# Attention scores from two float32r parts, two heads in the two row halves of TensorE, with three slots and a written order of jobs

## The chip, the cores and the metric

The kernel runs on one NeuronCore of a Trainium2 chip. The metric is device time in microseconds (us). TensorE does matrix products, VectorE (DVE), ScalarE (ACT) and GpSimd (POOL) work on elements, SyncE (SP) issues DMA transfers.

## The reference

A transformer block in float32 on x of 4 batches x 1024 tokens x 128: `x = x + attention(layernorm(x))`, then `x = x + experts(layernorm(x))`. The attention has 16 heads of width 8:

```
q, k, v = per-head projections of the normed x
scores  = q k^T / sqrt(8), causal; attn = softmax(scores); out = o_proj(attn v)
```

The expert layer is a shared gated unit plus 8 gated experts of width 64, weighted by the two largest router probabilities.

## The kernel before

**Projections.** Eight chunks of 512 tokens are normed, turned and projected. q and k are split into three bf16 parts whose sum is the float32 value: the high part by ScalarE (L622), the rest by VectorE (L987), the middle part by ScalarE (L628), the low part by GpSimd (L515). The parts go to DRAM (`store_parts`, L419) and come back per group (`load_group`, L374 and L376) into `q_ext` and `k_ext`, stacked along the contraction: 72 rows hold the nine products of parts times 8, rows up to 96 are filled with constants by DMA (L357, `fixed_rows`), and rows 96 to 98 hold the negated row maximum in three parts (`load_max`, L381 and L384).

**Groups.** The 64 pairs of batch and head are taken in 16 groups of four heads. For every group the scores are computed twice. First with queries on the partitions, to find each row's maximum: TensorE fills a bank (L761), adds the causal mask by a second matmul on the diagonal tile (L765), VectorE reduces it (L1023); two halves are joined (L1029), turned by TensorE (L769), negated and split (L1038 to L1045). This runs one to two groups ahead. Then with keys on the partitions (L798), the maximum subtracted by the extra rows; ScalarE takes the exponential into `probs` (L672), GpSimd sets the part above the diagonal to zero (L574), and TensorE multiplies by the values, with a column of ones for the softmax's sum (L785): four heads side by side in four column quarters of the array, summed over the eight key tiles in banks 0 and 1, copied out by ScalarE (L646).

**Order.** TensorE works in the order that it is given. `group_order` merges the jobs "exp", "max" and "value" by planned costs. The exponential jobs cycle through three PSUM banks, the maxima through another three; each job waits until its bank's last reader is done. All batches but the last are one loop over the batch with four groups in its body; at the end of each batch the last value pieces are done before the loop turns. In the last group the places of the maxima are used for the front of the expert layer (`front`).

**The lead and the end.** Before the first group, the maxima of group 0 and part of group 1 are found (`LEAD`, 64 units). After the last group the expert layer runs through eight chunks (L905, L907, L917).

Of the kernel before, what the change touches and what calls it, by code (L numbers as in the profile page):

```python
# [17 lines left out]
F32 = mybir.dt.float32  # L18
BF16 = mybir.dt.bfloat16
ALU = mybir.AluOpType  # L20
ACT = mybir.ActivationFunctionType
AX = mybir.AxisListType
# [24 lines left out]
PARTS = 3  # L47
KS = PARTS * PARTS * DK
KPAD = 96
KFULL = KPAD + PARTS  # L50
STORES = 2
LOADS = 2 * PARTS
O_STORES = HG + 1
PIECE = BANK
MAX_COST, EXP_COST = 192, 128
VALUE_LAG = 0.05
VALUE_GAP = 0.03
# [8 lines left out]
def block_kernel(nc, x, wq, wk, wv, wo, router, eg, eu, ed, sg, su, sd, out):  # L66
    with ExitStack() as ctx:
# [7 lines left out]

        q_parts = nc.dram_tensor("q_parts", [PARTS, DK, H, TOKENS], BF16, kind="Internal").ap()
        k_parts = nc.dram_tensor("k_parts", [H, DK, PARTS, TOKENS], BF16, kind="Internal").ap()
        m_rows = nc.dram_tensor("m_rows", [2, PARTS, HG * S], BF16, kind="Internal").ap()
# [8 lines left out]
        causal = sb("causal", [P, P], BF16)  # L87
        tie_edge = sb("tie_edge", [P, TPC, E, E])
        neg_half = sb("neg_half", [P, TPC])
        fixed_rows = sb("fixed_rows", [P, 2, CH], BF16)  # L90
# [12 lines left out]
        k_ext = sb("k_ext", [P, G, HG * S], BF16)  # L103
# [3 lines left out]
        max_low = sb("max_low", [P, 2, HG, ST])  # L107
        max_high = sb("max_high", [P, 2, HG, ST])
        neg_max = sb("neg_max", [HG * ST, 2, PARTS, P], BF16)
        neg_rest = sb("neg_rest", [HG * ST, 2, P])  # L110
# [4 lines left out]
        with ExitStack() as until_experts:  # L115
            q_ext = sb("q_ext", [P, G, HG * S], BF16, until_experts)
        with ExitStack() as experts_space:
            sb("experts_space", [P, G, HG * S], BF16, experts_space)

            with ExitStack() as stage1:  # L120
# [6 lines left out]
                qk_split = sb("qk_split", [P, 2, 2, PARTS, CH], BF16, stage1)  # L127
                qk_rest = sb("qk_rest", [P, 2, 2, CH], F32, stage1)
# [36 lines left out]
        def probs(k, h, lo, hi):  # L165

            return probs_long[:, k % 2, h, lo:hi] if k < SHORT else probs_short[k - SHORT][:, h, lo - k * P:hi - k * P]

        def exp_bank(number, cols):
            return bank(2 + number % EXP_RING, cols)  # L170

        def max_bank(number):
            return 2 + EXP_RING + number % MAX_RING
# [21 lines left out]
        mid_ready = sem("mid_ready")  # L195
        split_ready = sem("split_ready")
        split_stored = [sem(f"split_stored{i}") for i in range(2)]
        fixed_set = sem("fixed_set")
        fixed_loaded = sem("fixed_loaded")
# [8 lines left out]
        neg_max_ready = sem("neg_max_ready")  # L208
# [43 lines left out]
        def tile_units(ahead, t):  # L252

            return [(ahead, h, t, part, False) for h in range(HG)
                    for part in (("low", "high") if t >= LOWER else ("high",))]

        def max_cols(t, part):

            k0 = BANK if t >= LOWER and part == "high" else 0
            return k0, BANK if part == "low" else (t + 1) * P - k0  # L260

        EARLY_UNITS = [u for t in range(EARLY) for u in tile_units(2, t)]
        TURN = HG - 1
        EARLY_UNITS[TURN] = (*EARLY_UNITS[TURN][:4], True)
        MAX_UNITS = [u for t in reversed(range(EARLY, ST)) for u in tile_units(1, t)] + EARLY_UNITS
        LEAD = [(u[0] - 2, *u[1:4], False) for u in EARLY_UNITS] + [(u[0] - 1, *u[1:]) for u in MAX_UNITS]
        TURN_AT = len(MAX_UNITS) - len(EARLY_UNITS) + TURN
        UNITS = len(MAX_UNITS)  # L270
        LEAD_N = len(LEAD)

        ALL_UNITS = LEAD_N + NG * UNITS - len(EARLY_UNITS) + 1 - UNITS
        MAX_RING = 3
        EXP_RING = 3

        def exp_spans(k):

            return [(lo, min(lo + BANK, S)) for lo in range(k * P, S, BANK)]

        def exp_number(k, h=0, i=0):

            return HG * sum(len(exp_spans(j)) for j in range(k)) + h * len(exp_spans(k)) + i

        EXPS = exp_number(ST)
        assert CPB == 2 and EXPS % EXP_RING == 0 and UNITS % MAX_RING == 0

        def value_spans(k):

            ends = range(BANK, S + 1, BANK) if k == 0 else range(PIECE, S + 1, PIECE)  # L290
            return [(max(k * P, end - ends.step), end) for end in ends if end > k * P]

        def group_order():

            order = []

            def paced(items):
                whole, at = sum(c for c, _ in items), 0  # L300
                for cost, what in items:
                    order.append((at / whole, what))
                    at += cost

            paced([(hi - lo + EXP_COST, ("exp", k, h, i)) for k in range(ST) for h in range(HG)
                   for i, (lo, hi) in enumerate(exp_spans(k))])
            paced([(max_cols(t, part)[1] + MAX_COST, ("max", i)) for i, (_, _, t, part, _) in enumerate(MAX_UNITS)])
            begin = {what[1]: at for at, what in reversed(order) if what[0] == "exp"} | {ST: 1.0}
            for k in range(ST):
                for i in range(len(value_spans(k))):  # L310
                    at = begin[k + 1] + VALUE_LAG + i * VALUE_GAP
                    order.append((at % 1, ("value", k, i, at >= 1)))
# [916 lines left out]
```

## Time and profile before

| | |
|---|---|
| median of 3 runs | 742.43 us (741.46 to 742.54) |
| profiled execution, its own time | 740.12 us |
| its span, first to last instruction | 738.4 us |
| busy share of the span: TensorE, VectorE, ScalarE, GpSimd | 92%, 74%, 58%, 29% |

A row of a timeline gives the start in us from the start of the span, the duration, the engine, the line of the kernel, the operation, what it writes and reads with sizes, and in brackets how long the engine was idle before it and which work ended that. PE is TensorE's matmuls, PEld its weight loads; A row of windows gives a stretch, its length, then busy time and instructions of PE, PEld, DVE, ACT and POOL, the clock granted to TensorE as a share of 2.4 GHz, the busy share of the 16 DMA engines and GB/s. "issue" is time in which the engine waited for nothing that the profile shows. Matmuls are pipelined: one may start before the row of the one ahead has ended.

### The profile page before, as it was taken

How to read it: one execution, taken by the hardware profiler on the slowest of the kernel's cores; microseconds unless marked ns; L12 is line 12 of the kernel's file. 1: busy time of each engine (PE TensorE's matmuls, PEld its weight loads, DVE VectorE, ACT ScalarE, POOL GpSimd, SP SyncE). 2: the span in 40 equal slices, each digit the busy share in tenths (PEclk: the TensorE clock that was granted, in tenths of full speed). 3: DMA queues.
4: the chain of work that ended last, by engine and by line, in shares of the span. 5: the costliest groups of instructions: out<-in, count | busy, mean ns of one | idle time of the engine just before them, and what ended most of it. 6: DMA issues, size and time to landing. Idle time of an engine off the chain costs nothing.

```text
span 738.4 us, 16549 instructions
## 1 busy us (share of the span) xinstructions
PE 679.2 (92%) x4436; PEld 303.4 (41%) x4436; DVE 543.1 (74%) x1248; ACT 428.0 (58%) x933; POOL 211.0 (29%) x610
## 2 busy tenths in 40 slices
PE   4676999999979999997999999989999879999998
PEld 3342333334333333432333343333333236676765
DVE  6958988887858878785787878767883238777774
ACT  2542077676746767674676767656667754445431
POOL 4542023233222323322232332313234332211110
PEclk9886599999989999998999999999998999999999
DMA  7786202020230203023030302300023101311001
GB/s 185 215 237 189 47 2 68 13 73 12 67 72 12 72 8 73 19 60 72 12 71 10 73 17 62 72 16 12 4 63 92 37 13 50 94 43 43 14 14 29
DMA packets 40967, 43.12 MB, mean 58 GB/s; under 512 B 6998, under 2 KB 28982, under 8 KB 40822
## 3 DMA queue, kind: packets, MB, share of 16 engines
q1 hardware_dynamic: 40869, 41.99, 22.4%
q8 instruction: 41, 0.67, 0.4%
q14 instruction: 57, 0.46, 0.2%
HBM read 27.07 MB, written 13.24 MB: 55 GB/s over the span
## 4 chain that ended last, share of the span: by engine, by line
PE 73%; DVE 9%; issue 6%; ACT 4%; DMA 3%; POOL 2%; SPq 2%; ACTq 0%; POOLq 0%; DVEq 0%
PE ps L785 20%; PE ps L761 19%; PE ps L798 17%; PE ps L917 4%; PE ps L905 4%; PE ps L907 3%; PE ps L765 3%; DVE max_low L1023 3%; DVE max_high L1023 3%; DMA k_parts<-qk_split 1%; PE ps L816 1%; ACT probs_short L672 1%; ACT o_sb L646 1%; POOL qk_split L515 1%; PE ps L899 1%
## 5 line engine op out<-in xcount | busy, mean ns | idle before, releaser
L672 ACT ACTIVATE probs_long<-ps 128x512 f32<-128x512 f32 (+3 forms) x640 | 298.5, 531 | 179.3 <-PE ps L798 176.8
L1023 DVE TENSOR_REDUCE max_high<-ps 128x1 f32<-128x256 f32 (+3 forms) x512 | 235.0, 484 | 68.1 <-PE ps L765 64.7
L761 PE MATMUL ps<-k_ext,q_ext 96*128 96x512 bf16 (+3 forms) x768 | 259.7, 347 | 14.4 <-DVE qk_rest L987 6.8
L798 PE MATMUL ps<-q_ext,k_ext 99*128 99x512 bf16 (+3 forms) x768 | 247.9, 334 | 16.2 <-issue 8.3
L574 POOL TENSOR_SCALAR_AFFINE_SELECT probs_long<-probs_long 128x128 f32<-128x128 f32 x384 | 112.9, 294 | 361.9 <-ACT probs_long L672 359.4
L1023 DVE TENSOR_REDUCE max_low<-ps 128x1 f32<-128x512 f32 x256 | 175.2, 684 | 30.6 <-PE ps L761 30.3
L761 PEld LDWEIGHTS ps<-k_ext,q_ext 96*128 96x128 bf16 x768 | 75.6, 98 | 178.1 <-DVE max_high L1023 97.2
L785 PE MATMUL ps<-probs_long,v_ext 128*32 128x512 f32 (+3 forms) x1280 | 147.3, 532 | 0.3 <-ACT o_sb L646 0.2
L765 PE MATMUL ps<-causal,identb 128*128 128x128 bf16 x512 | 115.7, 229 | 0.0
L798 PEld LDWEIGHTS ps<-q_ext,k_ext 99*128 99x128 bf16 x768 | 74.1, 99 | 98.3 <-ACT probs_long L672 44.3
L765 PEld LDWEIGHTS ps<-causal,identb 128*128 128x128 bf16 x512 | 52.1, 102 | 17.7 <-issue 1.7
L693 ACT ACTIVATE silu<-ps 128x512 f32<-128x512 f32 x40 | 23.9, 597 | 53.1 <-PE ps L907 53.0
L917 PEld LDWEIGHTS ps<-down_w,act 128*128 128x128 f32 x320 | 40.4, 192 | 8.5 <-issue 7.7
L785 PEld LDWEIGHTS ps<-probs_long,v_ext 128*32 128x32 f32 x1280 | 25.2, 108 | 45.2 <-issue 28.5
L917 PE MATMUL ps<-down_w,act 128*128 128x128 f32 x320 | 42.7, 276 | 0.1
L905 PE MATMUL ps<-xn_t,gate_w 128*128 128x512 f32 x80 | 41.6, 601 | 0.0
L574 POOL TENSOR_SCALAR_AFFINE_SELECT probs_short<-probs_short 128x128 f32<-128x128 f32 x128 | 35.5, 296 | 19.6 <-ACT probs_short L672 19.2
L907 PE MATMUL ps<-xn_t,up_w 128*128 128x512 f32 x80 | 40.9, 592 | 0.0
L672 ACT ACTIVATE probs_short<-ps 128x256 f32<-128x256 f32 (+1 forms) x128 | 33.6, 343 | 11.8 <-PE ps L798 11.8
L1160 DVE TENSOR_TENSOR gated<-silu,ps 128x512 f32<-128x512 f32 x32 | 22.0, 687 | 5.2 <-ACT silu L693 5.2
L1163 DVE TENSOR_TENSOR act<-gated,ps 128x512 f32<-128x512 f32 x32 | 22.0, 687 | 3.5 <-PE ps L899 0.5
L907 PEld LDWEIGHTS ps<-xn_t,up_w 128*128 128x128 f32 x80 | 15.2, 190 | 19.1 <-issue 19.1
(96 smaller groups left out, 442.3 us busy)
## 6 DMA issues: line engine op xcount, KB each, us to landing
q_ext<-q_parts SPq DMA_DIRECT2D x48, 192.0 KB
k_ext<-k_parts SPq DMA_DIRECT2D x48, 192.0 KB
q_parts<-qk_split SPq DMA_DIRECT2D x8, 384.0 KB, 4.5
k_parts<-qk_split SPq DMA_DIRECT2D x8, 384.0 KB, 4.7
x_all<-L_attn_X SPq DMA_DIRECT2D x8, 256.0 KB, 4.4
o_dram<-o_sb SPq DMA_DIRECT2D x64, 32.0 KB
o_in<-o_dram SPq DMA_DIRECT2D x8, 256.0 KB, 3.2
linv_in<-linv_dram SPq DMA_DIRECT2D x8, 256.0 KB, 3.4
```

The source lines that it names most:

```text
L574: nc.gpsimd.affine_select(out=diag, in_=diag, compare_op=ALU.is_ge, fill=0.0, base=0, pattern=[[1, P]], channel_multiplier=-1).then_inc(ma ...
L672: nc.scalar.activation(probs(k, h, lo, hi), exp_bank(number, hi - lo), ACT.Exp) \
L693: nc.scalar.activation(silu[:, (par + j) % 2, :], bank(GATE_BANK[(par + j) % 2]), ACT.Silu) \
L761: mm = nc.tensor.matmul(bank(to, n), q_ext[0:KPAD, slot, h * S + t * P:h * S + (t + 1) * P], k_ext[0:KPAD, slot, h * S + k0:h * S + k0 + n ...
L765: mm = nc.tensor.matmul(ps[:, to * BANK + n - P:to * BANK + n], identb[:], causal[:], start=False, stop=True, skip_group_check=True)
L785: mm = nc.tensor.matmul(ps[h * HW:(h + 1) * HW, lo:hi], v_ext[:, g % 2, k, h, :], probs(k, h, lo, hi), start=k == 0, stop=k == ST - 1, ski ...
L798: nc.tensor.matmul(exp_bank(number, hi - lo), k_ext[0:KFULL, g, h * S + k * P:h * S + (k + 1) * P], q_ext[0:KFULL, g, h * S + lo:h * S + h ...
L905: nc.tensor.matmul(bank(GATE_BANK[slot]), gate_w[:, j * P:(j + 1) * P], xn2_t[:, par, :], start=True, stop=True)
L907: nc.tensor.matmul(bank(UP_BANK[slot]), up_w[:, j * P:(j + 1) * P], xn2_t[:, par, :], start=True, stop=True).then_inc(gate_ready, 1)
L917: mm = nc.tensor.matmul(ps[:, to:to + P], act[:, j, t * P:(t + 1) * P], down_w[:, j, :], start=j == 0 and t == 0, stop=j == FT - 1, skip_g ...
L1023: return nc.vector.tensor_reduce(to[:, mslot, h, t:t + 1], bank(max_bank(number), max_cols(t, part)[1]), axis=AX.X, op=ALU.max)
L1160: nc.vector.tensor_tensor(gated[:, slot, :], silu[:, slot, :], up, ALU.mult).then_inc(gate_up_free, 1)
```

## The change

[...] The four products of parts take 32 rows; with padding and two rows for the maximum one head takes 64. Two heads stand in partitions 0-63 and 64-127, and each score job issues one matmul for each half, into two banks next to each other. So a job fills a slot of two banks, read by one instruction of ScalarE or VectorE; three slots are shared by both kinds of job, in a written order. The diagonal tiles of the maxima are gathered into units of their own, two tiles of four heads each. Padding rows are set by GpSimd (`set_rows`). The loop over the batches now holds groups 1, 2, 3 and the next batch's group 0, so value pieces pass from one turn to the next, and more of the front of the expert layer stands inside the last group.

```diff
-PARTS = 3
+PARTS = 2
+PAIR = 2
+ROWS = P // PAIR
 KS = PARTS * PARTS * DK
-KPAD = 96
-KFULL = KPAD + PARTS
+KFULL = ROWS
+KMAX = KFULL - PARTS
-        k_ext = sb("k_ext", [P, G, HG * S], BF16)
+        k_ext = sb("k_ext", [P, G, HG // PAIR, S], F32R)
-                qk_split = sb("qk_split", [P, 2, 2, PARTS, CH], BF16, stage1)
-                qk_rest = sb("qk_rest", [P, 2, 2, CH], F32, stage1)
+                qk_split = sb("qk_split", [P, 2, 2, PARTS, CH], F32R, stage1)
...
+        def slot_banks(slot, cols):
+            return ps[:, (2 + PAIR * slot) * BANK:(2 + PAIR * (slot + 1)) * BANK] \
+                .rearrange("p (r n) -> p r n", r=PAIR)[:, :, 0:cols]
...
+        def spans(k):
+            return [(k * P, BANK), (BANK, S)] if k < LOWER else [(k * P, S)]
+        def shared(width):
+            return [(0, 1)] if 2 * width <= BANK else [(0,), (1,)]
+        EXP_UNITS = [(k, i, pairs) for k in range(ST) for i, (lo, hi) in enumerate(spans(k)) for pairs in shared(hi - lo)]
+        LATE_UNITS = [off(7, 1, 0), off(7, 1, 1), off(7, 2, 0), off(4, 1, 0), off(6, 1, 0), off(5, 1, 1),
+                      off(5, 1, 0), diag(4), off(5, 2, 0, 1), off(7, 2, 1), off(6, 2, 0, 1), off(4, 1, 1),
+                      off(6, 1, 1), diag(6)]
+        EARLY_UNITS = [off(3, 1, 0), off(1, 1, 0, 1), off(3, 1, 1), diag(2), diag(0), off(2, 1, 0, 1)]
+        ORDER_TEXT = (
+            "M0 V5.0+ E0 M1 E1 V6.0+ M2 V7.0+ E2 M3 E3 M4 E4 V0.0 E5 M5 E6 V0.1 M6 E7 M7 E8 M8 V1.0 M9 E9 M10 "
+            "V1.1 E10 M11 V2.0 E11 M12 E12 M13 E13 M14 V2.1 E14 M15 V3.0 E15 V3.1 M16 E16 M17 E17 M18 E18 M19 "
+            "V4.0 E19 ")
+        FRONTS = {2: 0, 8: 1, 12: 2, EXPS - 1: 3}
...
             def load_max(g, n):
...
-                sp.dma_start(q_ext[KPAD:KFULL, g, :], m_rows[g % 2, :, :]).then_inc(max_loaded[g], 16)
+                for r in range(PAIR):
+                    base, half = r * ROWS, HG * S // PAIR
+                    sp.dma_start(q_ext[base + KMAX:base + KFULL, g, :, :].bitcast(F32).rearrange("p s n -> p (s n)"),
+                                 m_rows[g % 2, :, r * half:(r + 1) * half]).then_inc(max_loaded[g], 16)
...
             for c in range(CPB, NC):
                 store_parts(c, c % 2)
-                if c - CPB < 2:
-                    load_group(0, c - CPB)
-            for g in range(2, G):
+                if c == CPB:
+                    sp.wait_ge(fixed_set, PAIR)
+                    load_group(0, 0)
+            sp.wait_ge(fixed_set, 2 * PAIR)
+            for g in range(1, G):
                 load_group(0, g)
...
+            def set_rows(g):
+                for at, (ext, value) in enumerate(((q_ext, 0.0), (k_ext, 1.0))):
+                    nc.gpsimd.memset(ext[:, g:g + 2, :, :].bitcast(F32), value).then_inc(fixed_set, 1)
+                    pool.wait_ge(fixed_set, g + at + 1)
+            invert_std1(0, 0)
+            invert_std1(1, 1)
+            pool.wait_ge(rstd_ready, 2)
+            set_rows(0)
+            invert_std1(2, 0)
...
+            def score_pair(slot, col, contraction, left, right, g, s, start=True):
+                for r in range(PAIR):
+                    rows = slice(r * ROWS, r * ROWS + contraction)
+                    to = (2 + PAIR * slot + r) * BANK + col
+                    (left_of, left_at), (right_of, lo, hi) = left, right
+                    mm = nc.tensor.matmul(ps[:, to:to + hi - lo], left_of[rows, g, s, left_at * P:(left_at + 1) * P],
+                                          right_of[rows, g, s, lo:hi], start=start, stop=True, skip_group_check=True)
+                return mm
+            def max_unit(u, slot, g):
+                if u[0] == "off":
+                    _, t, pairs, _, lo, hi = u
+                    for at, s in enumerate(pairs):
+                        mm = score_pair(slot, at * (hi - lo), KMAX, (q_ext, t), (k_ext, lo, hi), g, s)
+                    return mm
+                for s in range(HG // PAIR):
+                    for t in (u[1], u[1] + 1):
+                        col = (s * 2 + t - u[1]) * P
+                        score_pair(slot, col, KMAX, (q_ext, t), (k_ext, t * P, (t + 1) * P), g, s, start=col == 0)
+                for r in range(PAIR):
+                    mm = nc.tensor.matmul(slot_banks(slot, CH)[:, r, :], identb[:],
+                                          causal[:].rearrange("p c n -> p (c n)"), start=False, stop=True,
+                                          skip_group_check=True)
+                return mm
...
+            attention(0, (0,), False)
+            with pe.Fori(0, B - 1) as b:
+                attention(b, range(1, G), False)
+                attention(b + 1, (0,), False)
+            attention(B - 1, range(1, G), True)
```

Per group the change issues 48 float32r matmuls for 20 exponential jobs and 72 for 20 maxima jobs, with 8 masks of 512 columns.

## Rows read from the trace of the kernel before

**Rows 1.** Windows: stretch, length, busy us (instructions) by engine, granted clock, DMA share, GB/s.

```profile
0.00:60.10 60.10, 35.10 (x133) 21.12 (x134) 40.09 (x123) 26.65 (x51) 29.38 (x40) 0.88 0.76 203
60.10:91.50 31.40, 29.36 (x118) 9.96 (x118) 30.32 (x69) 1.38 (x4) 2.72 (x4) 0.58 0.50 125
...
142.10:172.70 30.60, 30.25 (x228) 11.76 (x227) 24.79 (x54) 21.45 (x52) 9.61 (x33) 1.00 0.19 47
...
560.20:604.40 44.20, 36.32 (x242) 13.05 (x242) 8.83 (x31) 29.19 (x73) 18.61 (x55) 0.92 0.09 24
```

**Rows 2.** Timeline of TensorE in a steady group, score jobs.

```profile
313.30 0.38 PE L761 MATMUL ps<-k_ext,q_ext 96*128 96x512 bf16 x1
313.30 0.10 PEld L765 LDWEIGHTS ps<-causal,identb 128*128 128x128 bf16 x1
313.51 0.22 PE L765 MATMUL ps<-causal,identb 128*128 128x128 bf16 x1
...
313.57 0.38 PE L798 MATMUL ps<-q_ext,k_ext 99*128 99x512 bf16 x1
```

**Rows 3.** Timeline of TensorE around a value piece.

```profile
336.51 0.22 PE L765 MATMUL ps<-causal,identb 128*128 128x128 bf16 x1
336.66 0.16 PEld L785 LDWEIGHTS ps<-probs_long,v_ext 128*32 128x32 f32 x8 [0.21 <-issue]
336.66 1.06 PE L785 MATMUL ps<-probs_long,v_ext 128*32 128x512 f32 x8
337.66 0.34 PE L798 MATMUL ps<-q_ext,k_ext 99*128 99x384 bf16 x1
```

**Rows 4.** Timeline of VectorE: the joins of the maxima, one per group.

```profile
172.66 0.18 DVE L1029 TENSOR_TENSOR max_high<-max_high,max_low 128x16 f32<-128x16 f32 x1
...
203.25 0.18 DVE L1029 TENSOR_TENSOR max_high<-max_high,max_low 128x16 f32<-128x16 f32 x1
...
240.22 0.18 DVE L1029 TENSOR_TENSOR max_high<-max_high,max_low 128x16 f32<-128x16 f32 x1
```

**Rows 5.** Timeline of VectorE: reduces without a gap.

```profile
78.29 0.68 DVE L1023 TENSOR_REDUCE max_low<-ps 128x1 f32<-128x512 f32 x1
78.89 0.41 DVE L1023 TENSOR_REDUCE max_high<-ps 128x1 f32<-128x256 f32 x1
79.22 0.68 DVE L1023 TENSOR_REDUCE max_low<-ps 128x1 f32<-128x512 f32 x1
```

**Rows 6.** Timeline of ScalarE: exponentials without a gap.

```profile
313.49 3.05 ACT L672 ACTIVATE probs_long<-ps 128x512 f32<-128x512 f32 x6 [0.30 <-PE ps L798]
...
338.90 1.22 ACT L672 ACTIVATE probs_short<-ps 128x256 f32<-128x256 f32 x4
```

**Rows 7.** The chain that ended last: four float32 products of 128 columns.

```profile
612.69 0.89 PE ps L917 x8
```

**Rows 8.** Timeline of TensorE after the loop's turn.

```profile
347.44 0.60 PE L798 MATMUL ps<-q_ext,k_ext 99*128 99x512 bf16 x1 [4.39 <-issue]
```

**Rows 9.** Timeline of GpSimd and VectorE in the projections.

```profile
1.49 0.53 POOL L487 MEMSET widen<- 128x512 bf16 x1
...
19.40 2.81 DVE L980 TENSOR_SCALAR xn<-x_all,mv,rstd 128x128 f32 x4
19.58 2.29 POOL L515 TENSOR_TENSOR qk_split<-qk_rest,qk_split 128x512 bf16<-128x512 f32 x2 [0.30 <-ACT qk_split L628]
```

**Rows 10.** The chain that ended last, late in the projections.

```profile
45.90 9.63 DMA k_parts<-qk_split
```

**Rows 11.** DMA issues: how many, size of each, median us to landing.

```profile
q_parts<-qk_split SPq DMA_DIRECT2D x8, 384.0 KB, 4.5
...
k_ext<-fixed_rows SPq DMA_DIRECT2D x1, 864.0 KB
```

**Rows 12.** Timeline of SyncE: the maxima's way to q_ext.

```profile
334.27 0.35 SPq L381 DMA_DIRECT2D m_rows<-neg_max  x1
335.77 0.24 SPq L384 DMA_DIRECT2D q_ext<-m_rows  x1
```

More of the change, by code:

```diff
@@ L19 @@
 BF16 = mybir.dt.bfloat16
+F32R = mybir.dt.float32r
 ALU = mybir.AluOpType
@@ L250, in block_kernel @@
         LOWER = ST // 2
[L252 to L266, printed above, removed]
@@ L281, in exp_number @@
[L281 to L312, printed above, removed]
-            return [what for _, what in sorted(order, key=lambda o: o[0])]
@@ new lines, in order_of, with last_order @@
+        def order_of(text):
+            found = []
+            for word in text.split():
+                if word[0] == "V":
+                    found.append(("value", tuple(int(c) for c in word[1:].rstrip("+").split(".")), word[-1] == "+"))
+                else:
+                    found.append(({"E": "exp", "M": "max"}[word[0]], int(word[1:])))
+            return found
+        ORDER = order_of(ORDER_TEXT)
+        FRONTS = {2: 0, 8: 1, 12: 2, EXPS - 1: 3}
+        def last_order():
+            found = []
+            for what in ORDER:
+                if what[0] == "exp" and what[1] in FRONTS:
+                    found.append(("front", FRONTS[what[1]]))
+                if what[0] != "max":
+                    found.append(what)
+            return found
@@ new lines, in block_kernel @@
+        CARRIED = [what for what in ORDER if what[0] == "value" and what[2]]
+        JOBS = len(MAX_UNITS) + EXPS
+        EVEN = JOBS // SLOTS * SLOTS
+        FULL_JOBS = [(*what, at % SLOTS if at < EVEN else (at + 1) % SLOTS)
+                     for at, what in enumerate(w for w in ORDER if w[0] != "value")]
+        SHORT_JOBS = [j for j in FULL_JOBS if j[0] == "exp" or j[1] < LATE or j[1] == TURN]
+        LAST_JOBS = [("exp", e, e % 2) for e in range(EXPS)]
+        assert len(FULL_JOBS) == UNITS + EXPS
@@ L551, in split_coef @@
             def split_coef(c):
-                high, mid, low = (coef_parts[:, :, :, p] for p in range(PARTS))
+                high, mid, low = (coef_parts[:, :, :, p] for p in range(COEF_PARTS))
                 pool.wait_ge(coef_high_ready, 2 * c + 2)
@@ L654, in exp_logits, with attention @@
                 nc.scalar.activation(lg_exp[:], lg[:], ACT.Exp).then_inc(lg_exp_ready, 1)
-            def attention(b, last):
-                for g in range(G):
+            def attention(b, groups, last):
+                for g in groups:
                     n = b * G + g
@@ L892, in coef_widen @@
+            pe.wait_ge(w_t_ready, 3)
+            attention(0, (0,), False)
+            with pe.Fori(0, B - 1) as b:
+                attention(b, range(1, G), False)
+                attention(b + 1, (0,), False)
+            attention(B - 1, range(1, G), True)
+            for _, which, _ in CARRIED:
+                value_piece(NG - 1, G - 1, *which)
             def coef_widen(c, j):
@@ L1049, in max_unit @@
+            def max_unit(u, slot, at, mslot, turn_slot, group, turn=False):
                 v.wait_ge(max_scores, at + 1)
-                if scores:
-                    ins = take_max(u, number, mslot)
+                if u is not None:
+                    ins = take_max(u, slot, mslot)
                     if not turn:
```

422 lines of the change are left out of this document (206 added, 216 removed).

## The prediction

> **What bounds the kernel now.** I read the time by stage first [rows 1]. Four stages follow each other: projections and the split of q and k to 60.1 us, maxima of the first group to 91.5, sixteen groups of heads to 604.4, the expert layer to the end. The reader should see that in a steady group (142.1 to 172.7) TensorE is busy 30.25 of 30.60 us at the full 2.4 GHz (granted 1.00), while VectorE has 24.79 and ScalarE 21.45. A busy TensorE is not yet a bound, since each matmul's row holds its own latency, so I next took starts against starts. The timeline of TensorE [rows 2] shows a 512-column bf16 matmul followed 0.21 us later by the next, and a 128-column one by 0.06; a value piece (eight instructions, four heads in four column quarters) holds the engine 1.00 us for 512 columns, and comes 0.15 us after the 128-column mask before it, 0.09 more than such a mask needs: call a change between the two kinds of tiling 0.10 [rows 3]. Per group: scores for the maxima and for the exponentials, 18,432 columns each, 36,864 x 0.215/512 = 15.5 us; 32 masks x 0.06 = 1.9; values, 4,608 columns, x 1.00/512 = 9.0; 12 changes of tiling 1.2. Sum 27.6 of a period of 30.59 [rows 4]: TensorE's order is the bound, and 3.0 us per group are waits that nothing hides.
>
> The other engines, start to start [rows 5]: VectorE 0.60 us for 512 columns and 0.33 for 256, so 1.05 ns a column and 0.06 an instruction; ScalarE, the last one's own tail included, 3.05/6 = 0.51 for 512 and 1.22/4 = 0.31 for 256 [rows 6], so 0.8 ns and 0.10.
>
> **The change in a group.** Scores come as pairs: two heads in rows 0-63 and 64-127, float32r operands, one instruction each. All columns stay: 18,432 for the exponentials; for the maxima 14,336 off the diagonal and 4,096 on it, the last now in 16 pairs of 128 columns with 8 masks of 512. Stay also: the value pieces.
>
> What a float32r matmul costs, and whether two row halves run side by side, no row shows. Bounds: below, one bf16 pass for both, 0.215 us per 512-column pair [rows 2]; above, the four passes of a float32 product, eight instructions for four products of 128 columns in 0.89 us, so 0.89 for 512 columns [rows 7], one head after the other, 1.78. I take the low end: the operands come already cut into short parts, as the bf16 ones of now do, so the nearest row is their single pass; and side by side is what the trace shows of column quarters: sixteen passes of 0.21 would be 3.4 us in line and took 1.00 [rows 3].
>
> What loading its weights costs: float32 loads of 128 columns come every 0.89/8 = 0.11 us [rows 7]. Below, nothing: a load sits wholly inside a running matmul on the same rows (both start at 313.30 [rows 2]). Above, all 120 loads in line, 0.11 each. I take the two loads of a pair together, 0.11 per pair, as eight loads of a value piece fit into 0.16 us [rows 3]: it shows only where a pair streams less, at 128 columns.
>
> TensorE then: pairs off the diagonal and for the exponentials, 16,384 x 0.215/512 = 6.9, plus 8 short pairs that cost 0.055 more, 7.3; diagonal 16 x 0.11 = 1.8; masks 8 x 0.215 = 1.7; values 9.0; 22 changes of tiling (12 values, two per diagonal unit's masks, two for the transpose) 2.2. Sum 22.0, 5.6 less.
>
> If a load could not start before the matmul that runs on its own half has ended, every pair would pay 0.11 ahead of its stream: 60 x 0.11 + 18,432 x 0.215/512 = 14.3 us for the pairs, 27.2 for TensorE. The load at 313.30 shows the contrary for bf16 [rows 2], so it is a rival and not the sum. The Trainium skill has this as a rule that speaks against the change ("TensorE: Matmul & The Clock Gate", Part 3, The mechanism): a weight load overlaps a running matmul only where the row group differs. By that rule the time would be the 712 of the rival below; the trace does not agree with it for matmuls of the whole array.
>
> VectorE: 18,432 x 1.05 ns = 19.4, 20 instructions x 0.06 = 1.2 instead of 48, and three short ones (join, two split steps) put at 0.33 each: 21.6. Reduces to several results, over two banks, have no row here; I take the plain rate, and 5% above as the bad bound. ScalarE: 18,432 x 0.8 ns = 14.7, 20 x 0.10 = 2.0, two copies 1.0: 17.7. GpSimd masks two heads per instruction, off the path: it has 9.61 busy of 30.60 [rows 1]; if a mask were late, the value piece behind it on TensorE would wait.
>
> The period: 22.0 plus the 3.0 of waits as now gives 25.0; VectorE's 21.6 now stands next to it, and three slots shared by both kinds of job couple the engines (a maxima unit of 1,024 columns holds its slot 1.1 us on VectorE, and TensorE, in order, waits with everything behind it), so I add 0.6: 25.6, or 5.0 less than 30.6. Bounds: 24.2 with almost all waits hidden, 27.0 with twice the added coupling and 5% on VectorE.
>
> From 91.5 to the last join at 560.2 [rows 1] lie 468.7 us, of which some 18.5 are extra at three loop boundaries (36.97 between joins against 30.59 [rows 4], and the like twice) and some 2 in the last batch: 448/30.6 = 14.65 periods. **Steady groups: 14.65 x 5.0 = -73.**
>
> **Loop boundaries.** TensorE waits 4.39 us there for nothing that the profile shows [rows 8]; that jump stays. The drain of value pieces ahead of it goes, since the loop now carries them over: **-4** for three.
>
> **The projections.** Removed: ScalarE's second copies, GpSimd's low part (two instructions, 2.29 us), and with it what seems to slow VectorE's normalisation (four instructions take 2.81 us while GpSimd runs) [rows 9]. But the stage also waits for DMA: the chain holds 9.63 us for one store that queued behind two group loads [rows 10], and the queue moves 203 GB/s at a share of 0.76 [rows 1]. Stores grow from 384 to 512 KB each, the fixed rows' 864 KB for k and the like for q vanish [rows 11]. Before the last chunk may be written, by the tensors' shapes: x 2.1 MB, weights 1.3, six chunks' stores 6.3, one group load 1.05, or 10.7 MB at 203 GB/s: 53 us. Padding by GpSimd: memset of 512 elements 0.53 [rows 9], so 4,096 about 4 us, two ahead of the third chunk's inverse, on a stretch where GpSimd is idle, two at the end; if not covered, up to 2 us on the chunk behind. **60.1 to 53: -7** (-3 to -12).
>
> **First maxima.** VectorE-bound, mostly at the lower clock of 1.2 GHz (0.58 granted [rows 1]): 64 reduces become 26: 38 x 0.06 = 2.3, and two split steps, **-3**.
>
> **Last group.** From the join at 560.2 to the expert layer 44.2 us, ScalarE only 29.19 busy [rows 1]: TensorE stands in order behind the second norm, and the coefficients' turn comes after all. Now the norm is spread over the group's order and the turn is inside: what is left of group 14, 6.5; ScalarE's 17.7 plus 0.8 for the front, with 2.5 us of waits, 21; tail and table load, 6.5. **34 against 44: -10** (-5 to -14). Maxima to q_ext: two DMAs instead of one behind a store; the load is issued 1.50 us after the store [rows 12], with five units of VectorE (some 5 us) to hide in; without that cover each group's first exponential is late by about 2 us.
>
> Sum: 73 + 4 + 7 + 3 + 10 = 97. The profiled execution took 740.1 (span 738.4 and 1.7 around it), so 643; the runs' median is 2.3 above it: **645**.
>
> **Rivals.**
> 1. *Weight loads show.* All in line: 60 x 0.22 = 13.2 + 1.7 + 9.0 + 2.2 = 26.1, period about 29: 14.65 x 3.4 more, 695. Or each waits for its own half: 27.2, a period of 30.2 with the 3.0 of waits: 14.65 x 4.6 more, 712. For: a float32 load takes as long as the two passes of 128 columns under it [rows 7], so nothing is to spare. Against: eight loads in 0.16 us [rows 3].
> 2. *The halves run one after the other* (the other side). Pairs cost two streams: 13.8 + 0.9 + diagonal 32 x 0.11 = 3.5, + 1.7 + 9.0 + 2.2 = 31.1, TensorE alone the bound, 2 us of waits: 33. 14.65 x 2.4 = +35, the other terms -22: 755. It decides from a period of 30.6 + 22/14.65 = 32.1. For: only column quarters are seen side by side. Against: the array's four quarters do run together.
> 3. *float32r takes four passes*, halves together: 18,432 x 0.89/512 = 32 + 12.9 = 45, period 46: about 950.
> 4. *VectorE's floor is reached*: 21.6 + 1.5 = 23.1: 608.
> 5. *The maxima come late*: 2 us a group, 674.
>
> **Chances.** Forecast 0.56 (own range 620 to 672, from periods of 24.2 to 27.0 and the ends of the projections and the last group), loads in line 0.12, loads behind their half 0.05, halves in line 0.10, four passes 0.05, floor 0.08, late maxima 0.04. The range takes the forecast, both cases of the loads, late maxima and the upper half of the floor: 610 to 715. Runs of before differ by 0.15%, so 0.2% is about what can be told from nothing. Faster 0.85, same 0.02, slower 0.13.
>
> **What would show it.** Period between joins 25.6; two matmuls of a pair starting within some 0.02 us, the next pair 0.21 later; no load outside a matmul; granted clock at 1.00 in a steady group (a lower one would make every term of TensorE wrong); VectorE busy about 85%; first maxima near 53 us; table load of the expert layer near 510. A first exponential waiting for q_ext<-m_rows shows rival 5.

## The result, and the profile after

The changed kernel takes 670.52 us (median of 4 runs, 667.08 to 672.62); the kernel before took 742.48 beside it on the same chip. The ratio is 0.9026, 95% interval 0.8981 to 0.9072: 72 us faster. The forecast was 645 with a range of 610 to 715. The profiled execution took 672.19 us, its span 670.5, against 643 forecast for it.

The windows of the changed kernel, cut at its own stages (columns as in [rows 1]), answer to [rows 1]; the fourth is a gap between two joins at a loop's turn.

```profile
0.00:54.00 54.00, 33.22 (x134) 21.02 (x134) 37.79 (x123) 18.74 (x36) 27.20 (x29) 0.94 0.71 218
54.00:84.10 30.10, 24.29 (x113) 12.46 (x113) 27.42 (x29) 0.00 (x0) 0.13 (x1) 0.53 0.68 142
131.50:157.90 26.40, 25.86 (x229) 11.76 (x225) 22.65 (x23) 19.26 (x23) 6.68 (x17) 1.00 0.23 49
...
321.80:356.70 34.90, 31.14 (x229) 13.39 (x225) 22.64 (x23) 19.47 (x23) 6.68 (x17) 0.80 0.17 38
496.90:536.60 39.70, 32.12 (x246) 13.61 (x243) 8.54 (x29) 25.98 (x34) 13.67 (x30) 0.87 0.16 46
```

VectorE's timeline gives the joins that answer to [rows 4]; the first pair is a steady group, the second a loop's turn.

```profile
131.47 0.27 DVE L1084 TENSOR_REDUCE max_all<-max_parts 128x32 f32<-128x96 f32 x1
...
157.92 0.26 DVE L1084 TENSOR_REDUCE max_all<-max_parts 128x32 f32<-128x96 f32 x1
...
321.76 0.26 DVE L1084 TENSOR_REDUCE max_all<-max_parts 128x32 f32<-128x96 f32 x1
...
356.73 0.27 DVE L1084 TENSOR_REDUCE max_all<-max_parts 128x32 f32<-128x96 f32 x1
```

So a steady group takes 26.44 us (26.41 to 26.45 in nine gaps), 30.59 before. The three gaps that hold a turn or lead into the last batch take 31.69, 34.97 and 33.52. The first reduce of the maxima starts at 54.52, the first exponential at 85.44, the last join is at 496.87, the expert layer begins at 536.6. The prediction cut the kernel before at 60.1 and 91.5; the same marks as here, first reduce and first exponential, stand in it at 60.59 and 90.61 (VectorE's and ScalarE's timelines of before), and the table uses these for both.

```profile
60.59 6.90 DVE L1023 TENSOR_REDUCE max_high<-ps 128x1 f32<-128x128 f32 x16 [0.56 <-PE ps L765]
```

```profile
90.61 0.60 ACT L672 ACTIVATE probs_long<-ps 128x512 f32<-128x512 f32 x1 [29.73 <-PE ps L798]
```

| part of the span | before | after | change | forecast |
|---|---|---|---|---|
| to the first reduce of the maxima | 60.6 | 54.5 | -6.1 | -7 |
| first reduce to first exponential ("first maxima") | 30.0 | 30.9 | +0.9 | -3 |
| groups, first exponential to the last join | 469.5 | 411.4 | -58.1 | -77 |
| of it: steady groups, 14.65 x (30.59 - 26.44) | | | -60.8 | -73 |
| of it: what the three long gaps hold beyond steady ones | 18.5 | 20.9 | +2.4 | -4 |
| last group | 44.2 | 39.7 | -4.5 | -10 |
| expert layer | 134.0 | 133.9 | -0.1 | 0 |

(+0.3 of the groups is left over, in the first and the last batch's.)

TensorE's timeline in that steady group, answering to [rows 2, 3]; both matmuls of a pair stand in one row, as x2 (at L776 a row's f32 is float32r, the type that the diff gives the two parts of q and k):

```profile
147.94 0.50 PE L776 MATMUL ps<-k_ext,q_ext 62*128 62x512 f32 x2
148.28 0.40 PE L776 MATMUL ps<-q_ext,k_ext 64*128 64x512 f32 x2
148.51 0.56 PE L776 MATMUL ps<-k_ext,q_ext 62*128 62x128 f32 x8
149.01 0.60 PE L799 MATMUL ps<-causal,identb 128*128 128x512 bf16 x2
...
152.06 1.06 PE L815 MATMUL ps<-probs_long,v_ext 128*32 128x512 f32 x8
153.06 0.50 PE L776 MATMUL ps<-q_ext,k_ext 64*128 64x512 f32 x2
153.39 0.40 PE L776 MATMUL ps<-k_ext,q_ext 62*128 62x512 f32 x2
```

Within a run of pairs the next starts 0.23 us after one of 512 columns (148.28 to 148.51): the price of one bf16 pass, for both heads. But the first pair after a value piece takes 0.33 (153.06 to 153.39), and its row 0.50 where the next one's is 0.40: there 0.10 more stands ahead of the stream, which the second experiment shows to be weight load. The weight loads of one shape in this group (count, busy us and mean ns of one, then idle time before them):

```profile
L776 PEld LDWEIGHTS ps<-k_ext,q_ext 62*128 62x128 f32 x72 | 5.9, 186 | 3.8 <-ACT probs_long L684 1.9 <-issue 0.8 <-DVE max_parts L1079 0.6
```

A float32r load takes 0.19 us, nearly as long as the 512-column stream that should hide it. The chain that ended last shows the other places where the forecast's time went, in order of time (start, us, what):

```profile
8.81 3.84 DVE xn L1031 x3
12.67 3.42 DVE xn L1031
...
38.26 6.00 DMA k_parts<-qk_split
...
425.82 1.96 DMA l_dram<-o_sb
...
508.09 2.52 issue
510.66 1.02 POOL rstd L560
511.70 2.28 DVE xn L1159 x4
```

The row of k_parts answers to [rows 10]. At a loop's turn TensorE's timeline shows the stall of [rows 8], shorter but followed by slow work:

```profile
329.14 0.44 PE L776 MATMUL ps<-q_ext,k_ext 64*128 64x128 f32 x4
332.93 0.79 PE L776 MATMUL ps<-k_ext,q_ext 62*128 62x512 f32 x2 [3.34 <-issue]
333.65 1.50 PE L815 MATMUL ps<-probs_long,v_ext 128*32 128x384 f32 x8
```

The value piece of 384 columns holds the engine 1.43 us here (333.65 to 335.08, granted 0.50) and 0.78 in a steady group (granted 1.00): the lower clock.

### The profile page after: what moved, and what is told of

Read it like the earlier page. It is cut to its first block, busy times and chain, and to the rows that moved or that the text cites. A ratio compares the mean times of both kernels' runs of the same rounds, so it can differ in the third digit from the quotient of the medians.

```text
span 670.5 us, 13551 instructions
## 1 busy us (share of the span) xinstructions
PE 611.5 (91%) x4436; PEld 310.6 (46%) x4436; DVE 505.4 (75%) x768; ACT 383.4 (57%) x469; POOL 159.1 (24%) x340
## 4 chain that ended last, share of the span: by engine, by line
PE 76%; DVE 11%; issue 5%; ACT 4%; DMA 2%; POOL 1%; SPq 1%; DVEq 0%; POOLq 0%; ACTq 0%
PE ps L776 30%; PE ps L815 22%; DVE max_parts L1079 7%; PE ps L958 5%; PE ps L960 5%; PE ps L970 5%; PE ps L799 4%; ACT probs_long L684 3%; DVE xn L1031 1%; PE ps L854 1%; PE ps L952 1%; PE ps L870 1%; DMA k_parts<-qk_split 1%; PE ps L753 1%; PE ps L863 1%
## 5 line engine op out<-in xcount | busy, mean ns | idle before, releaser
L1079 DVE TENSOR_REDUCE max_parts<-ps 128x2 f32<-128x1024 f32 (+4 forms) x320 | 350.7, 1116 | 75.1 <-PE ps L776 60.8
L684 ACT ACTIVATE probs_long<-ps 128x1024 f32<-128x1024 f32 (+2 forms) x288 | 269.1, 953 | 159.5 <-PE ps L776 158.3
L776 PE MATMUL ps<-k_ext,q_ext 62*128 62x128 f32 (+3 forms) x1152 | 155.5, 343 | 18.8 <-issue 7.1
L776 PE MATMUL ps<-q_ext,k_ext 64*128 64x512 f32 (+3 forms) x768 | 153.2, 425 | 11.8 <-DVE max_parts L1079 7.9
L587 POOL TENSOR_SCALAR_AFFINE_SELECT probs_long<-probs_long 128x256 f32<-128x256 f32 x192 | 76.7, 407 | 341.9 <-ACT probs_long L684 341.9
L776 PEld LDWEIGHTS ps<-k_ext,q_ext 62*128 62x128 f32 x1152 | 100.3, 199 | 83.7 <-ACT probs_long L684 30.9
L776 PEld LDWEIGHTS ps<-q_ext,k_ext 64*128 64x128 f32 x768 | 69.4, 191 | 142.0 <-DVE max_parts L1079 79.1
L815 PEld LDWEIGHTS ps<-probs_long,v_ext 128*32 128x32 f32 x1280 | 25.6, 109 | 35.1 <-issue 22.4
L799 PE MATMUL ps<-causal,identb 128*128 128x512 bf16 x128 | 41.3, 407 | 0.0
L684 ACT ACTIVATE probs_short<-ps 128x1024 f32<-128x1024 f32 (+1 forms) x32 | 26.0, 812 | 12.1 <-PE ps L776 10.6
L587 POOL TENSOR_SCALAR_AFFINE_SELECT probs_short<-probs_short 128x256 f32<-128x256 f32 x64 | 24.7, 407 | 25.2 <-ACT probs_short L684 25.2
```

What stands on the lines that cost most here:

```text
L587: nc.gpsimd.affine_select(out=diag, in_=diag, compare_op=ALU.is_ge, fill=0.0, base=0, pattern=[[0, PAIR], [1, P]], channel_multiplier=-1). ...
L684: nc.scalar.activation(heads.rearrange("p (s r) n -> p r s n", r=PAIR), slot_banks(slot, len(pairs) * (hi - lo)) .rearrange("p r (s n) -> ...
L776: mm = nc.tensor.matmul(ps[:, to:to + hi - lo], left_of[rows, g, s, left_at * P:(left_at + 1) * P], right_of[rows, g, s, lo:hi], start=sta ...
L799: mm = nc.tensor.matmul(slot_banks(slot, CH)[:, r, :], identb[:], causal[:].rearrange("p c n -> p (c n)"), start=False, stop=True, skip_gr ...
L815: mm = nc.tensor.matmul(ps[h * HW:(h + 1) * HW, lo:hi], v_ext[:, g % 2, k, h, :], probs(k, h, lo, hi), start=k == 0, stop=k == (LOWER if l ...
L1079: return nc.vector.tensor_reduce(to, scores, axis=AX.X, op=ALU.max)
```

## The experiments

**Is it the row halves side by side that pays?** Both matmuls of a pair read rows 0 to 63, so the second head's scores are replaced by the first's.

```diff
-                    rows = slice(r * ROWS, r * ROWS + contraction)
+                    rows = slice(0, contraction)
```

> Both matmuls of a pair read rows 0-63, so that they can't run side by side; the second head's scores are replaced by the first's, all else stays. If the gain comes from the halves running together, each pair costs a second stream: 18,432 columns x 0.215/512 = 7.7 us per group, period between joins from 26.4 to about 34, time about 780 us. If the gain comes from fewer and wider instructions on VectorE and ScalarE, the period stays below 28 and the time below 695.

Measured: 1176.25 us, a group in 61.39. Its windows over one group, and a pair of 512 columns in TensorE's timeline:

```profile
300.00:361.40 61.40, 61.40 (x227) 34.12 (x225) 23.10 (x23) 19.74 (x23) 6.72 (x17) 0.50 0.10 21
```

```profile
303.35 1.05 PE L776 MATMUL ps<-q_ext,k_ext 64*128 64x512 f32 x2
```

Side by side is essential: with the same number of matmuls TensorE is now busy without a gap, and the row of a pair lasts 1.05 us where it has 0.40 in the changed kernel, as its second matmul starts 0.43 us after the first and not 0.01. But the price is far above both expectations, since the granted clock is 0.50, 1.2 GHz, throughout the group; if it scaled with the clock, the same work would be some 30.7 us at 2.4 GHz (half of 61.4, an estimate), about the 31.1 that pairs in line were forecast to take. Why the clock stays low here, no run shows.

**Do the float32r weight loads show?** The same pairs, slots and order with two bf16 parts (less exact, and half the bytes moved).

```diff
-        k_ext = sb("k_ext", [P, G, HG // PAIR, S], F32R)
+        k_ext = sb("k_ext", [P, G, HG // PAIR, S], BF16)
```

(and the like for q_ext, neg_max, qk_split and the parts in DRAM)

> The same pairs, slots and order, with two bf16 parts in place of two float32r parts (less exact), and half the bytes for q and k. If what the period has above the sum (26.4 against 22.0 and waits) is float32r weight loads that show, about 0.10 us after each of 12 value pieces and some 8 stalls, the period falls by about 2 to 24.4. If it is waits for slots, the period stays within 0.3 of 26.4. In both cases the projections end earlier, as the stores are half.

Measured: 625.80 us, steady group 24.41. Windows of one group, two stretches of TensorE's timeline (a pair after a value piece, and four pairs of 128 columns ahead of their mask), and the loads:

```profile
120.00:144.40 24.40, 22.89 (x229) 6.88 (x233) 22.30 (x23) 19.20 (x23) 6.71 (x17) 1.00 0.13 30
```

```profile
143.68 0.39 PE L776 MATMUL ps<-q_ext,k_ext 64*128 64x512 bf16 x2
143.91 0.28 PE L776 MATMUL ps<-k_ext,q_ext 62*128 62x128 bf16 x4
```

```profile
141.04 0.39 PE L776 MATMUL ps<-k_ext,q_ext 62*128 62x128 bf16 x8
141.36 0.60 PE L799 MATMUL ps<-causal,identb 128*128 128x512 bf16 x2
```

```profile
L776 PEld LDWEIGHTS ps<-k_ext,q_ext 62*128 62x128 bf16 x72 | 3.0, 94 | 4.7 <-ACT probs_long L684 3.2 <-DVE max_parts L1079 0.6 <-issue 0.2
```

The load takes 94 ns in place of 186, the pair after a value piece (143.68) 0.23 in place of 0.33, four pairs of 128 columns up to their mask 0.32 (141.04 to 141.36) in place of 0.50 (148.51 to 149.01), and the group is 2.03 us shorter with VectorE and ScalarE as busy as before. (The halved transfers are not the cause: no wait of the changed kernel's group ends with a DMA.) At 0.092 us per load that is some 22 of the 60 pairs of a group whose load shows (an estimate, 2.03/0.092). A page of the Trainium skill has a rule beside this row ("TensorE: Matmul & The Clock Gate", Weight-path perf modes — Fast Weight Load (FWL) and DoubleRow): a faster weight load is on for 128 weights of a type that isn't FP32, measured there at about twice the speed. The two rows agree with it, if float32r counts as FP32.

**Is VectorE the bound of the group?** It reduces only the first half of each unit's columns; the maxima miss the rest.

```diff
-                    scores = slot_banks(slot, CH).rearrange("p r (c n) -> p r c n", n=P)
+                    scores = slot_banks(slot, CH).rearrange("p r (c n) -> p r c n", n=P)[:, :, :, 0:P // 2]
```

(and the same for the units off the diagonal)

> VectorE reduces only the first half of every maxima unit's columns (the maxima of the other half are left out), so its work falls from 21.6 to about 12 us a group; TensorE does all. If VectorE's hold on the shared slots makes TensorE's waits, the period falls from 26.4 to 24 or less. If TensorE's own sum sets it, the period stays above 25.7.

**Is it TensorE's sum?** The eight mask products of 512 columns of each group are left out; the maxima count masked columns.

```diff
-                for r in range(PAIR):
-                    mm = nc.tensor.matmul(slot_banks(slot, CH)[:, r, :], identb[:],
-                                          causal[:].rearrange("p c n -> p (c n)"), start=False, stop=True,
-                                          skip_group_check=True)
```

> The 8 mask matmuls of 512 columns per group are left out (the maxima then count masked columns too): TensorE loses 8 x 0.225 and 8 changes of tiling of 0.10, 2.6 us; VectorE keeps all. If TensorE's own sum is the bound, the period falls from 26.4 to about 24; if VectorE is, to 26 at the lowest.

**Or the two together?** The two diffs above at once:

> VectorE reduces only the first half of each unit's columns and the eight mask products of a group are left out, both at once (the maxima count masked columns and miss half of the others). Singly these gave steady group gaps of 25.97 and 26.15 us against 26.44. Theory: TensorE's row of work and VectorE's are two limits nearly equal, each hiding most of the other's relief; together they give more than the sum of the two (0.47 and 0.28): 25.0 us or less. Rival: a third thing bounds the group (the order in which the slots come free through ScalarE's exponentials); then together no more than the sum: 25.6 or more.

Measured: 647.67 us and 25.97 per group for the halved reduces, 661.06 and 26.15 without masks, 636.60 and 25.1 to 25.2 for both. Windows of a group, first the halved reduces, then no masks, then both:

```profile
118.30:144.30 26.00, 25.24 (x229) 11.49 (x225) 13.32 (x24) 19.34 (x23) 6.68 (x17) 1.00 0.22 50
```

```profile
125.40:151.60 26.20, 23.95 (x221) 11.27 (x217) 22.36 (x24) 19.22 (x23) 6.68 (x17) 1.00 0.19 49
```

```profile
119.60:144.80 25.20, 23.98 (x219) 11.13 (x217) 13.34 (x23) 19.21 (x23) 6.68 (x17) 1.00 0.26 51
```

Nine microseconds less on VectorE give 0.47, eight matmuls fewer on TensorE 0.28, both 1.24. That is more than their sum (0.75), so each did hide the other, but it lies between the two expectations (25.0 and 25.6): neither engine alone sets the group, and with both relieved something still holds it at 25.2. That the time hangs on a load of 0.09 us more than on nine of VectorE's fits a TensorE that works in order and must load again behind every value piece, mask or wait before it can stream; that is argued, and how waits and loads share the rest isn't settled. The halved reduces also shorten the first maxima from 30.9 to 24.3 us: there VectorE's work is most of the time.

**What do the long gaps hold?** TensorE's and ScalarE's loops over the batches written out straight.

```diff
-            with pe.Fori(0, B - 1) as b:
+            for b in range(B - 1):
```

(and ScalarE's alike)

> TensorE's and ScalarE's loop over the batches written out straight: the same instructions in the same order, no loop turn on these two engines. Theory: the three longer group gaps of the changed kernel (31.7, 34.9 and 33.5 us from one join to the next, where the steady gap is 26.4) are the stall at the turn (3.3 to 5.3 us) and the lower granted clock after it (0.77 to 0.80); without the turn each gap falls to 26.4..27.5, 18 to 20 us less in all: 651 to 655 us. Rival: the extra lies in fetching code, which straight code pays as well, spread over the gaps, or in VectorE's and GpSimd's own turn, which stays: 665 us or more.

Measured: 657.58 us (656.91 to 657.92), ratio 0.8868 (0.8849 to 0.8887). Windows of the three gaps in question:

```profile
210.20:236.80 26.60, 25.58 (x226) 11.64 (x225) 22.66 (x23) 19.32 (x23) 6.69 (x17) 1.00 0.24 49
316.60:343.20 26.60, 25.58 (x226) 11.67 (x225) 22.67 (x23) 19.29 (x23) 6.68 (x17) 1.00 0.20 48
396.50:429.60 33.10, 27.51 (x226) 12.59 (x225) 23.49 (x24) 19.23 (x23) 6.68 (x17) 0.90 0.21 45
```

The time lies between the two expectations. The theory holds for two gaps of three: 31.69 and 34.97 fall to some 26.6, the clock there stays at 1.00. The steady gap grew by 0.16, which I can't explain. The third gap stays, so it isn't the turn. VectorE's timeline in it shows what it is, and TensorE's what follows:

```profile
417.29 0.95 DVE L1116 RECIPROCAL l_inv<-l_in 128x128 f32<-128x128 f32 x1 [4.20 <-DMA l_in<-l_dram]
```

```profile
419.38 0.79 PE L776 MATMUL ps<-q_ext,k_ext 64*128 64x256 f32 x4 [4.73 <-DVE max_parts L1079]
```

The reciprocal of the first batches' sums stands in VectorE's queue among the maxima (L1132, at i = UNITS // 4), before its operand is back from DRAM; TensorE waits behind it.

**The start.** The two early memsets of padding rows done by VectorE while it waits for data.

```diff
-            pool.wait_ge(rstd_ready, 2)
-            set_rows(0)
...
+            nc.vector.memset(q_ext[:, 0:2, :, :].bitcast(F32), 0.0).then_inc(fixed_set, 1)
+            nc.vector.memset(k_ext[:, 0:2, :, :].bitcast(F32), 1.0).then_inc(fixed_set, 1)
```

(the memset of v_ext moves behind the projections, out of their way)

> The two memsets of padding rows that stand ahead of the first projections move from GpSimd to VectorE's idle start, before the first data lands. Theory: in the changed kernel GpSimd's memsets (8.84 to 15.9 us) hold up VectorE's eight normalisations (8.52 us in place of some 2.1), so the first store goes out late and the projections' transfers start late; without that the first maxima come 3 to 6 us earlier (48..51 in place of 54.0): 665 to 668 us. Rival: the projections are bound by their transfers and the lead is hidden: first maxima at 53.5 or later, time as the changed kernel's 670.5.

Measured: 668.22 us (665.03 to 669.41), ratio 0.9006 (0.8973 to 0.9039), whose interval overlaps that of the change: in the whole time not told apart. The step itself shows in VectorE's timeline, first the changed kernel's row and then this run's, and in this run's first store by SyncE (23.71 in the changed kernel):

```profile
7.57 8.52 DVE L1031 TENSOR_SCALAR xn<-x_all,mv,rstd 128x128 f32<-128x128 f32 x8
```

```profile
12.44 2.36 DVE L1030 TENSOR_SCALAR xn<-x_all,mv,rstd 128x128 f32<-128x128 f32 x8
```

```profile
21.02 0.40 SPq L430 DMA_DIRECT2D q_parts<-qk_split  x1
```

Eight normalisations take 2.36 us in place of 8.52, the first store goes out 2.7 us earlier, the first reduce starts at 50.73 in place of 54.52. But that start varies: seven other kernels here with the changed kernel's projections have it between 50.73 (the halved reduces) and 55.16, so the earlier first reduce is not shown to be this edit's.

**The last group.** The places of the front's four steps in the last group:

```diff
-        FRONTS = {2: 0, 8: 1, 12: 2, EXPS - 1: 3}
+        FRONTS = {1: 0, 11: 1, 14: 2, EXPS - 1: 3}
```

> Only the places change at which the closing steps of the last batch stand between exponentials of its last group (steps at units 1, 11, 14 in place of 2, 8, 12). Theory: the last group is 39.8 us and not 34 because TensorE, in order, stands at the second normalisation's products before VectorE and GpSimd have made it (chain: 2.5 us of issue, GpSimd's 1.0, VectorE's 2.3); standing later, the wait goes into other work: last group 36..38 us, 667 to 669 us. Rival: the chain's length counts and not its place; last group 39.5 or more, time the same or up to 2 us worse.

Measured: 668.42 us (667.67 to 670.73), ratio 0.9014 (0.8995 to 0.9033); the last group 38.3 in place of 39.7, just above the 36 to 38 expected. Right in direction, too small to be told in the whole.

**The last three diffs together** (straight loops, memsets on VectorE, the front's places):

> The three edits together (straight loop on TensorE and ScalarE, the first padding rows set in VectorE, the last closing steps later). If each theory holds the parts add: 18 to 20, 3 to 5 and 2 to 3 us off 670.5, so 643 to 648 us. If only the loop's theory holds, 651 to 655; if none, 670.

Measured: 654.55 us (653.49 to 655.69), ratio 0.8832 (0.8810 to 0.8854). As if nearly the loop alone held; the last group is at 35.9, the third gap still at 33.1.

**The third gap.** The reciprocal moved later among the maxima, in the changed kernel alone and on top of those three:

```diff
-                        if last and g < B - 1 and i == UNITS // 4:
+                        if last and g < B - 1 and i == UNITS // 2:
```

> The changed kernel with that reciprocal alone moved, loops as they were. Theory: only the third long gap falls (33.5 to 27..29 us, less 5), the first two stay at 31 to 35: some 665 us. Rival: the loops' end takes the place of the wait and the gap stays at 31 or more.

> The three edits of the version before, and VectorE's reciprocal of the first three batches' sums moved in its queue from before the last batch's sixth unit to before its eleventh. Theory: the one long gap that the straight loop left (33.1 us into the last batch, steady 26.6) is VectorE standing some 4.2 us at that reciprocal for its load, with TensorE idle 4.7 us behind it and at a lower granted clock after; later in the queue the load has landed, the gap falls to 27..28 and the time by 5 to 6 us: 648 to 650. Rival: the gap is the switch to the last batch's own code; 33 us and 654.5 as before.

Measured: 668.03 us in one run for the first, 658.02 (657.27 to 658.29), ratio 0.8871 (0.8847 to 0.8894), for the second, 3.5 us more than without, with intervals that just overlap. Windows of the third gap and the last group of the first, then the last group of the second:

```profile
408.30:435.30 27.00, 25.43 (x226) 11.72 (x225) 23.30 (x25) 19.33 (x23) 6.68 (x17) 1.00 0.26 55
489.30:532.30 43.00, 32.10 (x245) 14.04 (x241) 8.73 (x30) 25.96 (x34) 13.65 (x30) 0.88 0.21 60
```

```profile
477.40:522.40 45.00, 33.36 (x246) 14.27 (x243) 8.39 (x29) 26.17 (x35) 13.81 (x30) 0.81 0.20 57
```

The gap is gone (27.0 and 27.2), and the last group gives back half of it in the first (43.0 in place of 39.7) and more than all of it in the second (45.0 in place of 35.9). SyncE's and TensorE's timelines of the second kernel name how:

```profile
473.54 5.23 SPq L415 DMA_DIRECT2D linv_dram<-l_inv  x8
...
482.99 0.43 SPq L389 DMA_DIRECT2D m_rows<-neg_max  x1
```

```profile
489.64 0.80 PE L774 MATMUL ps<-q_ext,k_ext 64*128 64x512 f32 x2 [5.03 <-DMA q_ext<-m_rows]
```

The edit moved all three reciprocals. The third one's stores stand in SyncE's queue ahead of the last group's maxima, which now leave 5.6 us after their join (477.4) and not 1.4; TensorE waits 5.03 us for them, and the clock falls to 0.81 over the group.

**Only the first reciprocal later:**

```diff
+                        if last and g < B - 1 and i == (UNITS // 2 if g == 0 else UNITS // 4):
```

> As the last combined version, but only the first of the three reciprocals moves later; the second and third stand where the changed kernel has them. Theory: in the last version the long gap fell (33.1 to 27.2 us) but the last group grew from 35.9 to 45.0 us, because the third reciprocal came later too, SyncE's queue stored it (473.5 to 478.8 us) ahead of the last maxima, whose store went out 5.6 us after their join in place of 1.4, and TensorE waited 5.0 us for them. With the third reciprocal early both stay short: gap 27..28, last group 35.5..37, time 648 to 650 us. Rival: the last group's cost comes from the batch running ahead of its transfers; then it stays at 40 us or more, 652 to 658.

Measured: 649.00 us (648.23 to 653.22), ratio 0.8779 (0.8734 to 0.8824), its interval clear of the change's. Windows of the gap and of the last group:

```profile
396.00:423.00 27.00, 25.48 (x226) 11.70 (x225) 23.22 (x25) 19.26 (x23) 6.69 (x17) 1.00 0.26 55
476.70:514.20 37.50, 29.68 (x246) 12.60 (x243) 8.84 (x30) 26.24 (x35) 13.73 (x30) 0.95 0.14 39
```

Both stay short, as the theory had it (the last group a little above its 35.5 to 37): this version beats both kernels, the changed one by 2.7% (0.8779/0.9026). From the first combined version (0.8832, to 0.8810 at the lowest) the whole time does not tell it apart; the third gap does, 27.05 in place of 33.07.

## Why the prediction held, and where it did not

**Mechanism and direction: right, the size less so.** Every term of the sum was too favourable, 97 us in all where the span shows 68, and 670.52 lies only just inside the forecast's own range of 620 to 672. Pairs cost one pass for both heads, as the prediction chose without a row for it, the granted clock there is 1.00, VectorE is at 86% (22.65 of 26.40; forecast about 85%). The halves in line (rival 2) would have been the first experiment's world, with a clock on top that no case had. Four passes (rival 3) are ruled out by the pitch of 0.23.

**The period: mis-sized by 0.84 us, 12 us in all.** The term is the one for loading weights, "0.11 per pair ... it shows only where a pair streams less". At 128 columns it shows as forecast: four such pairs take 0.50 us up to their mask (forecast 4 x 0.11 and 0.10 for the change of tiling). What the term put at nothing is the pair right behind another kind of tiling, 12 value pieces and 4 pairs of masks in a group. Counted from start to start in the trace, these 16 pairs stand 0.10 to 0.11 each above the shortest of their width, 1.7 us in all, and 0.2 to 0.3 in a bf16 group. TensorE's own row of work then is some 24.3 us (shortest starts 21.9, these pairs 1.7, the load at 128 columns 0.7) where the forecast has 22.0, and 2.1 come on top where it has 3.6. So the period is off by 0.84 only because two misses partly cancel, and that was luck. The bf16 run prices what shows at 2.03 us per group. Both load rivals name this cost, and both are too dear: 695 for loads in line and 712 for loads behind their own half. The 712 goes with the rule quoted in the prediction from the Trainium skill ("TensorE: Matmul & The Clock Gate", Part 3, The mechanism), by which a load overlaps a running matmul only where the row group differs. The pitch of 0.23 at 148.28, one stream and no load of 0.19 on top, does not agree with it for two pairs on the same halves.

**Three slots couple the engines: not borne out in size.** The forecast added 0.6 to the 3.0 us of waits as before; 2.1 are left, and what holds the group at 25.2 with both engines relieved stays open. So the steady group is not TensorE's order alone, as the sum had it. VectorE's floor (rival 4) did not bind: bf16 pairs reach 24.41 with the same 22.3 on VectorE.

**Loop boundaries: wrong, +2.4 and not -4.** "That jump stays" was half the story. Each stall at a turn (3.34 at 332.93, 4.39 before [rows 8]) is followed by work at the lower clock, which I priced at nothing: the second gap holds 8.5 us beyond a steady one, at a granted 0.80. And the third holds no turn at all but VectorE's wait for the sums, 4.12 us, which I had not looked for in the kernel before. The straight loop and the moved reciprocal show both.

**Projections: -6.1 for -7.** One trace can't judge this term, as the first reduce moves by 4.4 us between kernels with the same projections. That transfers bound the stage, as forecast, fits the bf16 pairs: with half the bytes and the same memsets the first reduce comes at 47.27, 3.5 us ahead of the earliest of those. But "on a stretch where GpSimd is idle" named the wrong cover: the memsets run while VectorE normalises, and hold it up, although [rows 9] had four normalisations at 2.81 us beside a busy GpSimd.

**First maxima: +0.9 for -3.** VectorE's busy time did fall by 2.9 us (30.32 to 27.42, [rows 1]), and the stage did not shorten. I took all of VectorE's saving as time, and two things ate it. VectorE now waits 2.1 us among these reduces for TensorE's masks (0.6 for all causes before), at a granted clock of 0.53, so they last 29.5 us from first to last where they took 31.0. And the changed kernel lets TensorE start the first group's scores only when the last of these reduces is done (84.06), so the first exponential comes 1.4 us behind it; before, it came 1.0 us ahead of that end (91.61). TensorE's timeline shows the wait:

```profile
84.12 0.80 PE L776 MATMUL ps<-k_ext,q_ext 62*128 62x512 f32 x2 [1.73 <-DVE max_parts L1079]
```

**Last group: -4.5 for -10.** TensorE still stands in order ahead of the second norm (508.09 to 514.0 in the chain: wait, rstd, xn), and the clock falls to 0.87; I gave 2.5 us to such waits. With the steps elsewhere in the order it took 35.9, at a clock of 1.00, in the first combined version: the forecast's 34 was nearly to be had, but not by the change as it stands.

**Maxima late (rival 5): no.** Their load to q_ext went out 3.35 us after the store, 1.50 before [rows 12], and no wait for it is listed in the steady group; it showed in the last group where the reciprocals stood later (4.3 us with that edit alone, 5.0 in the second combined version), and once, 6.5 us at the first group, with both engines relieved.

```profile
133.89 0.35 SPq L389 DMA_DIRECT2D m_rows<-neg_max  x1
137.24 0.53 SPq L394 DMA_DIRECT2D q_ext<-m_rows  x2
```

## What to carry to other kernels

Price a weight load by the row of its own type, and charge it wherever TensorE comes out of another kind of tiling or the stream is too short to hide it, not per instruction. A stall of TensorE costs itself and then the work done at the lower clock after it, so a loop turn of 3 us cost 5 to 8 here and writing the loop out straight gave some 12 to 13. Before moving a step in one engine's queue, follow what its result starts in the DMA queue, since the 6 us saved in one group came back as 9 in another.

## What the runs showed of the hardware

- With all pairs in one row half, TensorE was busy 61.40 of 61.40 us and yet had 1.2 GHz granted (0.50) for the whole group; with both halves in use it had 2.4 GHz (1.00) with gaps.
- A GpSimd memset of 3.5 us stopped VectorE's normalisation for its whole length: instructions that take 0.34 us without one took 3.4 to 3.6, and ended within 0.15 us after it (the chain's rows at 8.81 and 12.67; the memsets ran from 8.84 to 12.35 and from 12.41 to 15.94). The Trainium skill has it so ("SBUF — State Buffer", SBUF: two separate sides): VectorE and GpSimd share one pair of ports under a lock held for a whole instruction. The trace agrees, at 8.52 us for eight normalisations against 2.36 without memsets.
